# The rows' way back from the experts moved into attention, fewer expert tiles and down products, separate load buffers

**Trace summary.** The page is one execution under the profiler, slowest core; times in us unless marked ns, Lnnn a source line. Parts: engine busy times, 40 slices in busy tenths (PEclk is TensorE's granted clock), DMA queues, the critical chain, the costliest instruction groups (busy, mean ns, idle before and its releaser), DMA issues. The chain is left out here.

```text
span 1788.2 us, 76589 instructions
## 1 busy us (share of the span) xinstructions
PE 1593.9 (89%) x32043; PEld 1222.2 (68%) x32043; DVE 1184.0 (66%) x4252; ACT 911.5 (51%) x3320; POOL 601.9 (34%) x1805
## 2 busy tenths in 40 slices
PE   6999999999999999997399974788888887799999
PEld 5999999999999999997266642355555555544444
DVE  5778888887877778887744427565666676573231
ACT  5555555555555556555245445366666677432130
POOL 0333333333333333333445434143333333580000
PEclk9999999999999999655599985798989889799999
DMA  5110101111100111101447444000000000130001
GB/s 173 45 31 11 50 20 41 29 29 40 49 25 5 34 45 46 37 22 57 150 130 252 132 145 145 35 1 1 2 2 1 2 1 2 42 100 23 26 0 48
DMA packets 45735, 90.76 MB, mean 51 GB/s; under 512 B 6736, under 2 KB 25296, under 8 KB 45392
## 3 DMA queue, kind: packets, MB, share of 16 engines
q1 hardware_dynamic: 38992, 64.89, 11.6%
q0 software_dynamic: 6400, 20.98, 3.5%
HBM read 66.90 MB, written 18.87 MB: 48 GB/s over the span
## 5 line engine op out<-in xcount | busy, mean ns | idle before, releaser
L402 PE MATMUL bank<-arena 128*128 128x8 f16 x12288 | 501.2, 170 | 9.7 <-issue 5.1
L405 PE MATMUL bank<-arena 128*128 128x16 f16 x12288 | 496.8, 182 | 3.1 <-issue 2.2
L402 PEld LDWEIGHTS bank<-arena 128*128 128x128 f16 x12288 | 412.0, 97 | 39.1 <-ACT bank L498 19.1
L405 PEld LDWEIGHTS bank<-arena 128*128 128x128 f16 x12288 | 412.3, 97 | 4.3 <-issue 3.2
L664 POOL TENSOR_TENSOR arena<-arena 128x16 f32<-128x16 f32 x512 | 116.8, 228 | 542.7 <-DVE arena L607 527.9
L468 ACT ACTIVATE arena<-arena 128x16 f32<-128x16 f32 x512 | 114.6, 224 | 307.0 <-DVE arena L586 306.7
L597 DVE TENSOR_TENSOR_SCAN arena<-arena,bank 128x64 f32<-128x64 f32 x512 | 147.1, 287 | 19.4 <-ACT arena L468 2.5
L586 DVE TENSOR_REDUCE arena<-bank 128x16 f32<-128x48 f32 x512 | 100.2, 196 | 84.4 <-PE bank L405 79.3
L1958 PE MATMUL bank<-arena 128*128 128x512 f16 x704 | 152.3, 379 | 1.7 <-PEq L1461 1.7
L375 PE MATMUL bank<-arena 128*128 128x256 f16 x1008 | 148.6, 274 | 1.6 <-issue 1.6
L1496 PE MATMUL bank<-arena 128*128 128x512 f16 x576 | 142.7, 402 | 4.5 <-DVE arena L1752 4.5
(11 more groups left out here) (202 smaller groups left out, 2752.5 us busy)
## 6 DMA issues: line engine op xcount, KB each, us to landing
arena<-yrows SPq DMA_DIRECT2D x16, 512.0 KB, 4.2
arena<-in_wgu SPq DMA_DIRECT2D x48, 128.0 KB, 2.2
arena<-in_xT SPq DMA_DIRECT2D x32, 128.0 KB, 2.2
hrows<-arena SPq DMA_DIRECT2D x16, 256.0 KB, 4.0
arena<-in_xtok SPq DMA_DIRECT2D x16, 256.0 KB, 8.9
out_y<-arena SPq DMA_DIRECT2D x16, 256.0 KB, 2.0
arena<-in_wih SPq DMA_DIRECT2D x4, 768.0 KB, 6.4
arena<-in_whh SPq DMA_DIRECT2D x4, 768.0 KB, 5.4
```

The lines of the kernel that those rows point to most:

```text
L402: mm = nc.tensor.matmul(dst[:, j * B:(j + 1) * B, 1], w, h[:, 0], start=home not in opened, stop=False, skip_group_check=True)
L405: mm = nc.tensor.matmul(dst[:, j * B:(j + 1) * B, 1:3], w, h.rearrange("p a c -> p c a"), start=home not in opened, stop=False, skip_group ...
```

**Old kernel.**

| what | value |
|---|---|
| median of three runs | 1795.61 us |
| the profiled execution | 1789.96 us, its span 1788.2 us |
| busy over the span | TensorE 1593.9 us (89%), VectorE 1184.0, ScalarE 911.5, GpSimd 601.9 |
| 0 to 50 us (prologue) | TensorE busy 35.47 us, granted clock 0.93 |
| 20 to 25 us / 25 to 30 us | DMA share 0.91 / 0.03 |
| 940 to 960 us (expert tiles) | TensorE busy 20.00 us, VectorE 9.39, ScalarE 10.70, clock 1.00 |
| 1064 to 1080 us (way back) | TensorE busy 2.36 us, VectorE 7.16, ScalarE 7.33, clock 0.50 |
| 1080 to 1090 us (way back) | TensorE busy 4.61 us in 18 matmuls, VectorE 7.97, ScalarE 6.51, clock 0.50 |
| 1250 to 1350 us (attention) | TensorE busy 84.37 us, VectorE 67.08, ScalarE 69.10, GpSimd 35.61, clock 0.91 |

**Task.**

```python
# layer 0: x += moe(gru(cond, x))
scores = einsum('bsd,ed->bse', x, w_gate_router); top 2 of 8; softmax over the 2
gate, up = einsum('bsd,efd->bsef', ...)           # F = 192 per expert
out = einsum('bsef,edf,bse->bsd', silu(gate) * up, w_down_proj, weights)
# layer 1: x += ffn(attention(x, cond))
xn = rms_norm(x, g_norm) * (1.0 + scale) + shift  # scale, shift from cond
q, k, v = split(xn @ W_qkv); q, k = rms_norm(q, g_q), rms_norm(k, g_k)
o = softmax(q @ k.T * d ** -0.5) @ v; o = o + o @ W_out
y = bitlinear(sigmoid(bitlinear(o, w1)) * bitlinear(o, w2), w3)
```

**Patch.** The expert tiles become at most 39 instead of 40. A tile's hidden row of 192 is cut into 128 and 64 instead of two halves of 96; the two rests of 64, the high and the low part, stand side by side in one block of 128, so a tile has three turns and five down products instead of four and six. Rows are turned two tiles ahead instead of one.

The way back moves into the block of attention. Eight row blocks are summed, and six turned, before attention, mixed with the projections of batch 0. The others go two per batch through the first five batches: GpSimd sums, VectorE adds x and applies scale and shift, ScalarE squares, takes roots and scales, TensorE turns. Within attention the preparation of the next batch moves one head earlier, and the first projection of batch b + 2 moves to the end of batch b, between the store of its maxima and the transposed scores; the low part of the normed x goes from VectorE to GpSimd for batches 1 to 7. The first ternary weights are loaded when the way back is done, instead of at the block's start.

In the prologue the eight parts of the GRU's weights have a buffer each instead of four in turn, the x blocks come in one DMA each, and the first window's fill work starts a step later. The core of the diff:

```diff
-FH = F // 2
-TILES = 2 * NTOK // P + E
+FR = F - P
+TILES = (2 * NTOK + E * (P - 1)) // P
...
+        raw_whh = Mem(arena, base).take([KT, G3], F32)
...
-        raw = m.take([4, G3], F32)
+        raw_wih = m.take([KT, G3], F32)
...
+        FIRST_FILLS = (0,) + (5, 5, 5, 5, 4) * 5 + (4,) * 6
...
-            return window + 1, range(sum(FILLS[:i]) if t > 0 else 0, sum(FILLS[:i + 1]))
+            fills_at = FILLS if window > 0 else FIRST_FILLS
+            return window + 1, range(sum(fills_at[:i]), sum(fills_at[:i + 1]))
...
                 def load_x(c, first):
-                    if c > 1:
-                        sp.wait_ge(x_lo, (c - 1) * KT)
+                    sp.wait_ge(x_lo, (c - 1) * KT)
                     for k in range(KT):
-                        if c > 1:
-                            sp.wait_ge(r_pre[0], first + k)
+                        sp.wait_ge(r_pre[0], first + k)
                         sp.dma_start(xc[:, k, half_of(c)], xT[:, k, bass.ts(c, GC)]).then_inc(x_in[c % 2], 16)
 
                 def load_weight(i):
-                    if i >= 4:
-
-                        sp.wait_ge(w_lo, i - 3)
                     src = wih if i < KT else whh
-                    sp.dma_start(raw[:, i % 4, :], src[:, i % KT, :]).then_inc(raw_in[i % 4], 16)
...
-                load_x(0, 0)
-                load_weight(0)
+                sp.dma_start(xc[:, :, half_of(0)], xT[:, :, bass.ts(0, GC)]).then_inc(x_in[0], 16)
+                for i in range(KT):
+                    load_weight(i)
                 sp.dma_start(cst[:, :], consts).then_inc(small_in, 16)
                 sp.dma_start(bia[:, :, :], bias).then_inc(small_in, 16)
                 sp.dma_start(cond[:, :, :], condT).then_inc(small_in, 16)
                 sp.dma_start(av[:, :], avec).then_inc(small_in, 16)
                 sp.dma_start(gq[:, :, :], gqk).then_inc(small_in, 16)
                 sp.dma_start(wrf[:, :, :], wr).then_inc(small_in, 16)
-                for i in range(1, 2 * KT):
+                for i in range(KT, 2 * KT):
                     load_weight(i)
-                load_x(1, 0)
+                sp.dma_start(xc[:, :, half_of(1)], xT[:, :, bass.ts(1, GC)]).then_inc(x_in[1], 16)
...
+                for i in range(KT):
+                    high_w(i)
                 act.wait_ge(small_in, 6 * 16)
                 A.activation(id1[:, :], ident, ACT.Copy).then_inc(consts_done, 1)
                 h0 = cond.rearrange("p a b -> p (a b)")
                 A.activation(inh[:, :, 1], h0, ACT.Copy, scale=-SX).then_inc(h_init, 1)
                 A.activation(inh[:, :, 2], h0, ACT.Copy, scale=SX).then_inc(h_init, 1)
                 A.activation(mv[:, 1, 0, :, 2], h0, ACT.Copy, scale=SX).then_inc(h_init, 1)
-                for i in range(1, 2 * KT):
+                for i in range(KT, 2 * KT):
                     high_w(i)
...
 
 
...
+        hidT = m.take([2, 3, P], F16)
         yo = m.take([3, D], F32)
         assert m.at <= base + 8 * KT * GM * P
 
...
-                    sp.wait_ge(y_out[i], 16 * len(range(i, TILES, 3)))
-                for g in range(NG):
-                    if g >= 4:
-                        sp.wait_ge(ysum_done, g - 3)
-                    sp.dma_start(yb[:, g % 4], yrows[2 * g * P:2 * (g + 1) * P, :].rearrange("(p a) d -> p a d", a=2))\
-                        .then_inc(yb_in[g % 4], 16)
 
             @block.tensor
...
                         pe.wait_ge(hT_done, i - 1)
-                    for part in range(2):
-                        for half in range(2):
-                            at = (2 * part + half) * P
-                            mm = nc.tensor.transpose(bank[4 + i % 2].bitcast(F16)[0:FH, at:at + P],
-                                                     hid[:, i % 2, part, half * FH:(half + 1) * FH], id1[:, :])
+                    for at in range(0, 3 * P, P):
...
-                    for h_, w_ in ((0, 0), (0, 1), (1, 0)):
-                        for half in range(2):
-                            mm = nc.tensor.matmul(bank[6 + i % 2][:, :], hidT[0:FH, i % 2, h_, half, :],
-                                                  wdns[0:FH, w_, half, bass.ds(e, 1), :], start=(n == 0), stop=(n == 5))
-                            n += 1
+                    for slot, w_, rest in ((0, 0, 0), (0, 1, 0), (1, 0, 1), (1, 1, 1), (2, 0, 0)):
+                        mm = nc.tensor.matmul(bank[6 + i % 2][:, :], hidT[:, i % 2, slot, :],
+                                              wdns[:, w_, rest, bass.ds(e, 1), :], start=(n == 0), stop=(n == 4))
+                        n += 1
                     mm.then_inc(yt_mm, 1)
...
                         turn_hidden(i - 1)
-                    if 0 < i < TILES - 1:
-                        turn_x(i + 1)
+                    if i < TILES - 2:
+                        turn_x(i + 2)
                     if i > 1:
                         down(i - 2, expert[i - 2])
-                for g in range(NG):
...
                 def low_hidden(i):
                     dve.wait_ge(hid_hi, i + 1)
-                    V.tensor_tensor(hid[:, i % 2, 1, :], hf[:, i % 2, :], hid[:, i % 2, 0, :],
+                    V.tensor_tensor(hid[:, i % 2, F:2 * P], hf[:, i % 2, P:F], hid[:, i % 2, P:F], ALU.subtract)
+                    V.tensor_tensor(hid[:, i % 2, 2 * P:3 * P], hf[:, i % 2, 0:P], hid[:, i % 2, 0:P],
                                     ALU.subtract).then_inc(hid_lo, 1)
...
-                    if 0 < i < TILES - 1:
-                        take_x(i + 1)
+                    if i < TILES - 2:
+                        take_x(i + 2)
                     low_hidden(i)
...
-                for g in range(NG + 2):
-                    if g < NG:
-                        residual(g)
-                    if g > 1:
-                        adaptive(g - 2)
-                    if g < NG:
-                        invert(g)
...
         pl = m.take([3, 2, S], F16)
         rc = m.take([2, 4], F32)
         of = m.take([2, H, DH], F32)
+        unit1 = m.take([D], F32)
+        ssq = m.take([NG], F32)
+        rms = m.take([NG], F32)
+        rinv = m.take([NG], F32)
         assert m.at <= loads_at
         m = Mem(arena, mc.at)
         oTp = m.take([2, 2, KT, S], F16)
-
+        ysum = m.take([2, D], F32)
+        square = m.take([D], F32)
         assert m.at <= raw_tl
+        m = Mem(arena, raw_tl)
+        yb = m.take([4, 2, D], F32)
+        unit_x = [m.take([D], F32), unit1]
+        assert m.at <= ARENA - 4 * NTOK * KT
+        EARLY = 6
+        SUMMED = EARLY + 2
+
+        def turned_in(b):
+
+            return range(EARLY + 2 * b, min(EARLY + 2 * b + 2, NG))
+
+        def summed_in(b):
+
+            return range(SUMMED + 2 * b, min(SUMMED + 2 * b + 2, NG))
+
+        def turn_bank(g):
+            return bank[4 + 3 * (g % 2)]
 
         KC = SX * SX
         POOL_LOW = 8
 
-        PROJECT_AT = {0: 0, 1: 1, 2: 2, 3: 3, 5: 4, 6: 5}
-        ROOT_AT = 4
-        NORM_AT = {4: (0,), 5: (1, 2, 3)}
-        SPLIT_AT = {5: (0, 1), 6: (2, 3)}
-        LOW_AT = {6: (0, 1), 7: (2, 3)}
-        OUT_AT = {4: 0, 7: 1}
-        O2_AT = {7: (0,), 8: (1,)}
-        STACK_AT = {8: (0,), 9: (1,), 10: (2,), 13: (3,)}
-        MAX_AT = {9: (0, 1), 10: (2, 3), 11: (4, 5, 6), 12: (7, 8), 13: (9, 10), 14: (11, 12), 15: (13, 14)}
+        PROJECT_AT = {0: 1, 1: 2, 2: 3, 4: 4, 5: 5}
+        SQUARES_AT = {1: (0, 1), 2: (2,), 3: (3,)}
+        ROOT_AT = 3
+        NORM_AT = {3: (0,), 4: (1, 2, 3)}
+        SPLIT_AT = {4: (0, 1), 5: (2, 3)}
+        LOW_AT = {5: (0, 1), 6: (2, 3)}
...
-                for mt in range(3):
-                    load_ternary(sp, mt)
-                load_max(0)
-                for b in range(B - 1):
-                    load_max(b + 1)
+                def load_rows(g):
+                    if g >= 4:
+                        sp.wait_ge(ysum_done, g - 3)
+                    sp.dma_start(yb[:, g % 4], yrows[2 * g * P:2 * (g + 1) * P, :].rearrange("(p a) d -> p a d", a=2))\
+                        .then_inc(yb_in[g % 4], 16)
+
+                for i in range(3):
+                    sp.wait_ge(yrow_out[i], 16 * len(range(i, TILES, 3)))
+                for g in range(SUMMED + 4):
+                    load_rows(g)
+                for b in range(B):
+                    load_max(b)
+                    for g in summed_in(b + 2):
+                        load_rows(g)
+                    if b == (NG - EARLY) // 2 + 1:
+                        sp.wait_ge(ysum_done, NG)
+                        sp.wait_ge(turn_mm, NG)
+                        for mt in range(3):
+                            load_ternary(sp, mt)
 
             @block.tensor
             def _(pe):
+                def turn_back(g):
+                    pe.wait_ge(unit_done, g + 1)
+                    if g >= 2:
+                        pe.wait_ge(xnf_done, g - 1)
+                    for k in range(KT):
...
                         if h == 0 and not last:
 
```

(213 more changed lines are left out.)

112 lines of the change are left out of this document (35 added, 77 removed).

**After the run.** Run time went down by 2.3%.

The changed kernel takes 1753.97 us, the median of four runs (1750.6 to 1756.81), beside 1795.3 us for the kernel before in the same comparison: a ratio of 0.9767, with a 95% interval of 0.9744 to 0.979. That is 41.3 us less.

What follows compares the result with a forecast made beforehand. TensorE was taken to bound the experts, a four-engine chain and row loads the way back, TensorE then the maxima wait attention; 14.5 + 23 + 10 + 3, about 50 us off 1795.6, predicted 1746 us, range 1729 to 1766.

Steps and rivals of the forecast that it cites:

- The way back: Between experts and attention: ten of 16 row blocks leave this stretch at about 2.2 us each, 22 us; 23 us less counted.
- the filled wait: Attention: a projection fills TensorE's 2.67 us idle for the row of maxima, saving 19 us and up over seven batches.
- row work: Attention: five batches take in two row blocks each; 1.5 to 2 us shows per batch, 9 us added.
- attention's term: Attention: 19 us and up saved at the waits for maxima, 9 us added by moved row blocks; net 10 us less.
- the experts' term: Experts' tiles: 0.27 us off each of 39 tiles, plus the fortieth tile's 4.0 us; 14.5 us less.
- the prologue's: Prologue: loads keep the DMA full until about 25 us, so separate buffers give only some 3 us.
- The slower outcome: Attention: all moved work in series on the batches' chain, 60 us against 40 us gained elsewhere, about 1815 us; slower 0.03.

**Why the prediction was right in its total, and where its sum was off.**

**The outcome and its causes.** The kernel went from 1795.3 to 1753.97 us, 41.3 us faster; 1746 us with a range of 1729 to 1766 had been predicted. Two things made it faster: cheaper expert tiles, one fewer of them (16.8 us in the traces), and the order within attention with the filled wait (15.9 us, by the kernel that has this order but no row work inside: its attention took 384.8 us against 400.7 us before). A third, the prologue, gave 1.8 us in the changed kernel's trace and 5.6 us in those of four more kernels with the same prologue. The move of the rows into attention, which gave the change its name, brought nothing: with all sixteen blocks put back ahead of attention and all else kept, the ratio to the kernel before was 0.9762 (0.9718 to 0.9805) against 0.9767 (0.9744 to 0.979). That the total lay within the range does not confirm the sum, and is in part luck: attention's term alone was 16.8 us off, where the range left 20 us on its slow side, and the experts' term and, in four of the five traces, the prologue's came out 2 to 3 us better than counted.

**The experts: right, slightly low.** One down product and one turn fewer were put at 0.27 us a tile, and the fortieth tile at 4.0 us, 14.5 us in all. With that work put back, forty tiles with a fourth turn and a sixth down product, the tile took 3.92 us instead of 3.64 us, which is the 0.27 us within rounding, and the stretch became 12.9 us longer. The other 4 us of the 16.8 us are a tile that fell from 4.02 to 3.92 us for another reason. By the traces that is likely the turning of the rows two tiles ahead, because before, each gate product started 0.15 us behind VectorE's copy of the rows turned for it; no run tried it alone. Packing the two rests of 64 rows side by side in one product is free here: 379 ns at 96 rows as at 128. The Trainium skill gives the start-to-start time of back-to-back matmuls by the number of columns that they stream (TensorE: Matmul & The Clock Gate, "Wait — 56ns, not 53.3ns?"); the equal records agree.

**The way back: the size came out, with errors inside.** 23 us were predicted, 22 of them for ten blocks at 2.2 us, and this stretch with the preparation of batch 0 became 23.5 us shorter. The 2.2 us were read from 18 turns in 10 us; ten blocks in a row took 2.46 us each (1079.87 to 1104.51 us). With the ten blocks put back the stretch grew by 22.4 us. The first turn came 18.75 us after the last down product, against 14.8 us before. The rows' sums used to stand in the same block of instructions as the experts; now they stand in the next, and GpSimd first passes the boundary (idle until 1050.91 us, with its last scatter issued at 1043.25 us) and fills three constants, which takes until 1055.0 us. These 4 us were not foreseen, and the rest of the stretch, in which projections and turns are now mixed, made up for them.

**Attention: the step that failed.** The prediction took 19 us off for the filled wait and added only 9 us for the row work, 1.5 to 2 us in each of five batches, for a net gain of 10 us; attention became 6.8 us longer. The row work was mis-sized: it cost 22.7 us, since attention took 407.5 us with it and 384.8 us with all rows put back ahead of attention. The five batches with row work took 52.1, 53.3, 55.4, 54.0 and 51.7 us, and 49.5, 50.4, 47.7, 47.8 and 47.8 us without. The other 3 us of the miss lie in the filled wait and the new order, which gave 15.9 us and not 19. For the 1.5 to 2 us the prediction gave no row, only that TensorE leads early in a batch; on the mean the engines looked partly idle, VectorE busy 67 of 100 us and ScalarE 69. But just there, in the early heads, TensorE runs in order without slack and waits for what ScalarE does next. Two turns take 1.3 us of TensorE per batch, and 1.36 us more went on waiting for ScalarE's scaling in front of them, a wait that the prediction put at nothing. Putting each turn behind the projection of its head, with the work unchanged, shortened attention by 7.3 us. The rest was not taken apart by a run. Part of it goes with the two blocks' squares, roots and sums: the fifth batch, which has none, is 2.0 us shorter than the mean of the four that have them. The slower outcome that the prediction named, all the moved work in series at 60 us, came true by a little more than a third.

**The filled wait: right in kind, somewhat short in size.** 2.67 us of idle time went from each of six batches (the last still waits 1.75 us), and the projection behind it fell from 3.8 to 4.9 us to 2.75 us wherever the clock stayed up. In the kernel before, the stretch from 1208.90 to 1214.55 us, behind such a wait, shows a granted clock of 0.54; in the changed kernel 1382.57 to 1388.41 us shows 1.00. The projection in the gap does not always escape: at the end of the third batch it took 4.06 us at a granted clock of 0.65. Without row work the batches became 3.2 us shorter (47.8 against 51.0 us). How much of the 15.9 us is the fill, and how much the preparation one head earlier and the work given to GpSimd, was not separated. With the gap opened again and both projections stacked in the first head, attention took 30.8 us longer, more than the 15 to 20 us expected, and more than the fill gained over the kernel before, where the two projections stood in separate heads: in one batch the two ran at a clock of 0.67 and took 7.89 us instead of 5.5 us. The Trainium skill (TensorE: Matmul & The Clock Gate, "What's actually happening") says that the lower clock is the default and that activity releases it; the trace of before agrees: ahead of the scores and a projection that took 3.93 us, in a stretch with a granted clock of 0.60, TensorE had been busy for 0.97 of 3.68 us, and the clock was 1.00 again in the stretch that follows.

**Prologue: 3 us predicted.** The first GRU step began at 34.9 us before and at 33.1 us in the changed kernel's trace; in four more kernels with the same prologue it began at 29.3 us in every trace. In the slower trace the last input products ahead of that step ran 5.30 us instead of 2.79 us. The GRU's 256 steps varied as well, from 787.5 to 793.7 us between traces with the same code, so some us of any single time here say nothing about the change.

**What to carry to other kernels.**

Moving work from a stretch where it is exposed into one that looks partly idle gains only what the second stretch can hide: compare the cost per unit at both ends (here 2.2 us a block outside and 2.3 us inside) before counting the first as profit. If work must be moved in, put it on each in-order engine behind the instruction that the critical engine needs next: the same turns one place later were worth 7.3 us. A short wait of TensorE at a stage's end deserves a piece of independent work, because more than the wait can be lost: behind each wait of 2.67 us here the projection took 1.1 to 2.1 us longer than its 2.75 us at full clock.

**What the runs showed of the hardware.**

Switching ScalarE's function table took 1.28 us, and the next activation followed within 0.02 us (table load at 1242.30 us, exponential at 1243.60 us in the changed kernel). The Trainium skill (ScalarE: Activation LUTs, "What ACT_TABLE_LOAD costs") gives 1283 ns, as the trace has it, and about 1380 ns of drain besides, which does not show in this place. Each batch switches twice, and the row work's roots, placed between the two, added no switch.

The end of one block of instructions and the start of the next is not free: ScalarE's last activation ended at 1042.8 us and its first in the next block began at 1050.91 us, 8.1 us with no work of its own. Part of this is GpSimd's last scatters, issued until 1044.2 us.
